# A graph attention network on one core: SP fetches one tile of 64 in each group of layer one row by row, and a store moves from SP's queue to ScalarE's

## The diff under test

The first tile of each group of layer one (index 0 of 64) is no longer gathered by POOL. VectorE writes the row numbers of these tiles to a buffer `singles`, which SP stores to DRAM. In the loop SP loads 128 row numbers per group, reads them into registers 32 at a time, and issues 128 DMAs of one row each into the buffer. TensorE waits for these and for the 63 gathers of POOL. The store of each chunk of layer two's table, and the store of the packed keys ahead of the loop, are issued from ScalarE's queue instead of SP's. `weight` shares its buffer with `z`.

```diff
@@ -573,6 +573,7 @@
     keys = tiles_of(room(BLOCKS * (P + 2)).bitcast(I32))
     node = tiles_of(room(BLOCKS * (P + 2)))
     field, loop, row = (tiles_of(room(BLOCKS * P)) for _ in range(3))
+    singles = tiles_of(room(BLOCKS * P).bitcast(I32))
     marks = room(3 * BLOCKS * P // 2).bitcast(BF16).rearrange("p (x b e) -> p x b e", x=3, b=BLOCKS)
 
     keys_in = [m.sem(f"keys_in{n}") for n in range(len(parts))]
@@ -582,6 +583,7 @@
     rows_out = m.sem("rows_out")
     places_out = m.sem("places_out")
     marks_in = m.sem("marks_in")
+    singles_out = m.sem("singles_out")
 
     def sync(sp):
         t = dram["keys"].tensor
@@ -591,6 +593,9 @@
 
     def sync_marks(sp):
         sp.wait_ge(rows_ready, len(parts))
+        for half in range(2):
+            sp.dma_start(dram["singles"].rearrange("(b t) e -> t b e", t=2)[half:half + 1],
+                         singles[half * ROWS:half * ROWS + 1, :, :]).then_inc(singles_out, 16)
         for half in range(2):
             for x in range(3):
                 sp.dma_start(keep["marks"][:, x, half::2, :], marks[half * ROWS:(half + 1) * ROWS, x]
@@ -634,6 +639,10 @@
             mine.did(v.scalar_tensor_tensor(out=row_now, in0=row_now, scalar=-1.0, in1=field_now,
                                             op0=ALU.add, op1=ALU.add))
             mine.did(v.tensor_tensor(loop_now, own, node_now[:, :, 1:2].to_broadcast([P, hi - lo, P]), ALU.subtract))
+            dve.wait_ge(step, mine.n - 1)
+            for half in range(2):
+                of = slice(half * ROWS, half * ROWS + 1)
+                mine.did(v.tensor_copy(singles[of, lo:hi, :], row[of, lo:hi, :]))
             mine.did(v.tensor_tensor(starts, own, node_now[:, :, 0:P], ALU.not_equal))
             mine.did(v.tensor_tensor(ends[:, :, ::-1], own, node_now[:, :, 2:P + 2], ALU.not_equal))
             mine.settle()
@@ -654,7 +663,8 @@
     def marked(eng):
         eng.wait_ge(marks_in, 16 * 6)
 
-    return {"sync": sync, "sync_marks": sync_marks, "tensor": tensor, "scalar": scalar, "vector": vector, "marked": marked}
+    return {"sync": sync, "sync_marks": sync_marks, "tensor": tensor, "scalar": scalar, "vector": vector, "marked": marked,
+            "singles_out": singles_out}
 
 
 def index_asked(nc, dram, keep, m, room, marks_of):
@@ -836,9 +846,9 @@
     def sync_keys(sp):
         sp.dma_start(keys, dram["keys"][1:1 + P * COLS].rearrange("(p c) -> p c", p=P)).then_inc(keys_in, 16)
 
-    def sync_packed(sp):
-        sp.wait_ge(packed_ready, 1)
-        sp.dma_start(dram["granules"].rearrange("(p g) e -> p (g e)", p=P), packed).then_inc(granules_out, 16)
+    def store_packed(act):
+        act.wait_ge(packed_ready, 1)
+        act.dma_start(dram["granules"].rearrange("(p g) e -> p (g e)", p=P), packed).then_inc(granules_out, 16)
 
     def gpsimd(pool):
         nc.gpsimd.iota(wanted[:, :], [[1, SHIFTS]], base=-1, channel_multiplier=PER_TILE,
@@ -878,6 +888,7 @@
         act.wait_ge(fields_ready, 1)
         nc.scalar.copy(nodes, node).then_inc(converted, 1)
         nc.scalar.copy(edges, edge).then_inc(converted, 1)
+        store_packed(act)
         act.wait_ge(bounds_ready, 1)
         for n in range(SHIFTS):
             act.wait_ge(spread, n + 1)
@@ -1010,7 +1021,7 @@
                                   ALU.arith_shift_right))
         dve.sem_inc(chosen_ready, 1)
 
-    return {"sync_keys": sync_keys, "sync_packed": sync_packed, "gpsimd": gpsimd, "fetch": fetch, "tensor": tensor,
+    return {"sync_keys": sync_keys, "gpsimd": gpsimd, "fetch": fetch, "tensor": tensor,
             "scalar": scalar, "vector": vector}
 
 
@@ -1146,9 +1157,9 @@
 
     table = dram["table2"].rearrange("(n b p) c -> p n b c", b=CHUNK, p=P)
 
-    def store(sp, n, c, slot=0):
-        sp.wait_ge(rows_copied, n + 2)
-        sp.dma_start(table[:, bass.ds(c, 1)].rearrange("p o b c -> p (o b) c"), rooms[slot][2][:, :, :]
+    def store(eng, n, c, slot=0):
+        eng.wait_ge(rows_copied, n + 2)
+        eng.dma_start(table[:, bass.ds(c, 1)].rearrange("p o b c -> p (o b) c"), rooms[slot][2][:, :, :]
                      ).then_inc(stored, 16)
 
     def first(eng, what):
@@ -1240,18 +1251,16 @@
     def loop_scalar(act, c):
         parts(act, c)
         copy_rows(act, c)
-
-    def loop_sync(sp):
-        with sp.Fori(0, EARLY) as c:
-            store(sp, c, c)
+        store(act, c, c)
 
     return {"first": first, "more_room": more_room,
-            "loop": {"tensor": loop_tensor, "vector": loop_vector, "scalar": loop_scalar, "sync": loop_sync},
+            "loop": {"tensor": loop_tensor, "vector": loop_vector, "scalar": loop_scalar},
             "tail": {"tensor": tail_tensor, "vector": tail_vector, "scalar": tail_scalar, "sync": tail_sync},
             "again": {"tensor": again_tensor, "vector": again_vector, "scalar": again_scalar, "sync": again_sync}}
 
 
-def sum_messages(nc, table, keep, marks, acc, heads, stage, rows, always, meanwhile=None, update=None, general=None):
+def sum_messages(nc, table, keep, marks, acc, heads, stage, rows, always, meanwhile=None, update=None, general=None,
+                 dram_singles=None):
 
 
 
@@ -1279,7 +1288,7 @@
         top = m.sbuf("top", [rows, heads, P])
         dst_score = m.sbuf("dst_score", [rows, heads, P])
         z = m.sbuf("z", [rows, heads, P])
-        weight = m.sbuf("weight", [rows, heads, P])
+        weight = z
         old = m.sbuf("old", [1, heads])
         factor = m.sbuf("factor", [1, heads])
         ps_scores = m.psum("ps_scores", [rows, both, P])
@@ -1311,6 +1320,12 @@
         onehot_ready = m.sem("onehot_ready")
         summed = m.sem("summed")
         added = m.sem("added")
+        alone = 1 if meanwhile else 0
+        if alone:
+            single_rows = m.sbuf("single_rows", [1, 2, P], I32)
+            list_in = m.sem("list_in")
+            single_landed = [m.sem("single_landed_even"), m.sem("single_landed_odd")]
+            sp_passed = m.sem("sp_passed")
         meanwhile = meanwhile(m, ps_sum, rows_now, rows_copied, added) if meanwhile else {}
         pairs = always // 2
         if update:
@@ -1360,7 +1375,7 @@
 
                     wait_alone(pool, summed, (2 * i + half + 1) * rows, pool_passed)
                     wait_alone(pool, rows_copied, 2 * i + half + 1, pool_passed)
-                    for r in range(half * rows, (half + 1) * rows):
+                    for r in range(half * rows + alone, (half + 1) * rows):
                         nc.gpsimd.indirect_dma_start(
                             fetched[:, r, :], None, table,
                             bass.IndirectOffsetOnAxis(ap=rows_now[:, r:r + 1], axis=0)).then_inc(landed[half], 16)
@@ -1379,7 +1394,24 @@
                 meanwhile["sync"](sp)
             if update:
                 update["first"](sp, "sync")
-                update["loop"]["sync"](sp)
+                sp.wait_ge(meanwhile["singles_out"], 32)
+
+                def two_groups(i):
+                    for half in range(2):
+                        sp.dma_start(single_rows[:, half, :], dram_singles[bass.ds(2 * i + half, 1), :]
+                                     ).then_inc(list_in, 16)
+                    wait_alone(sp, list_in, 32 * i + 32, sp_passed)
+                    for half in range(2):
+                        wait_alone(sp, summed, (2 * i + half + 1) * rows, sp_passed)
+                        for e in range(0, P, REG_BATCH):
+                            _, batch = nc.values_load_multi_w_load_instructions(
+                                single_rows[0:1, half, e:e + REG_BATCH], engines=[mybir.EngineType.SP], min_val=0,
+                                max_val=NODES, skip_runtime_bounds_check_because="rows are nodes or the one beyond")
+                            for n, at in enumerate(batch):
+                                sp.dma_start(fetched[e + n:e + n + 1, half * rows, :], table[bass.ds(at, 1), :]
+                                             ).then_inc(single_landed[half], 16)
+
+                each_run(sp, [(0, pairs)], two_groups)
                 update["tail"]["sync"](sp)
             if general:
                 for _ in in_general(sp, "sync"):
@@ -1395,7 +1427,9 @@
                 for half in range(2):
                     group = 2 * i + half
                     at = []
-                    wait_alone(pe, landed[half], (i + 1) * (16 * rows), pe_passed)
+                    if alone:
+                        wait_alone(pe, single_landed[half], (i + 1) * (16 * P), pe_passed)
+                    wait_alone(pe, landed[half], (i + 1) * (16 * (rows - alone)), pe_passed)
                     tiles = slice(half * rows, (half + 1) * rows)
                     for c in range(both):
                         t = nc.tensor.transpose(ps_scores[:, c, :], fetched[:, tiles, LOADS + c], ident[:, :])
@@ -1903,7 +1937,7 @@
          "user": a["L0_rec_user_emb"], "fc_w": a["L0_rec_fc_w"], "fc_b": a["L0_rec_fc_b"],
          "user_idx": a["r_user_idx"], "ctx_idx": a["r_context_idx"]}
```

(7 more changed lines are left out.)

## What the kernel has to compute

```python
def gat_conv(x, src, dst, W, att_src, att_dst, bias, heads):
    h = (x @ W).reshape(N, heads, Fout)
    a_s = jnp.einsum('nhc,hc->nh', h, att_src)
    a_d = jnp.einsum('nhc,hc->nh', h, att_dst)
    e = jax.nn.leaky_relu(a_s[src] + a_d[dst], NEG_SLOPE)
    m = jax.ops.segment_max(e, dst, num_segments=N)
    ex = jnp.exp(e - m[dst])
    denom = jax.ops.segment_sum(ex, dst, num_segments=N)
    alpha = ex / (denom[dst] + 1e-16)
    msg = h[src] * alpha[:, :, None]
    out = jax.ops.segment_sum(msg, dst, num_segments=N)
    return out.reshape(N, heads * Fout) + bias
N = service_emb.shape[0]                       # 12500 nodes, 200000 edges and a self-loop each
g = gat_conv(service_emb, src, dst, W1, att_src1, att_dst1, b1, heads=2)
g = gat_conv(jax.nn.elu(g), src, dst, W2, att_src2, att_dst2, b2, heads=1)
ctx = g[context_idx].reshape(2048, -1)         # context_idx: [2048, 3]
x = jnp.concatenate([user_emb[user_idx], ctx], axis=1)
return x @ fc_w + fc_b                         # [2048, 12500]
```

## Where the time went without the edit

| what | value |
|---|---|
| time, median of 3 runs | 3478.76 us (3477.21 to 3479.38) |
| the profiled execution's own time | 3477.79 us |
| its span | 3476.0 us |
| busy in the span: PE / PEld / DVE / ACT / POOL | 2002.0 / 1189.8 / 2561.7 / 160.3 / 1893.0 us |
| first gather of layer one is issued at | 468.28 us |
| TensorE starts the first group at | 581.57 us |

### Its profile

How to read it: one execution, slowest core, us unless ns; L and a number is a source line. 1 busy time by engine, 2 the same in 40 slices (tenths; PEclk the granted TensorE clock), 3 DMA queues, 4 the chain that set the end, 5 groups by cost and what they waited for, 6 DMA issues and landing times. The chain is left out here.

```text
span 3476.0 us, 35242 instructions
## 1 busy us (share of the span) xinstructions
PE 2002.0 (58%) x8007; PEld 1189.8 (34%) x8008; DVE 2561.7 (74%) x6020; ACT 160.3 (5%) x434; POOL 1893.0 (54%) x1960
## 2 busy tenths in 40 slices
PE   1221113555666555556566666655556146999999
PEld 1211101122332222223232232222223124888887
DVE  9999987777777777777877777777777355555554
ACT  0000002000000000000000000000000000000000
POOL 1410057777777777777777777777772763300000
PEclk6555555877778877777777778877777567999999
DMA  2100021111111111111111111111110116855544
GB/s 94 41 0 0 0 59 37 29 30 29 31 32 30 31 30 30 30 30 30 30 30 31 30 31 31 30 30 30 30 25 7 28 23 165 221 220 230 229 192 192
DMA packets 108045, 211.27 MB, mean 61 GB/s; under 512 B 60979, under 2 KB 64115, under 8 KB 95311
## 3 DMA queue, kind: packets, MB, share of 16 engines
q0 software_dynamic: 62016, 65.49, 12.8%
q1 hardware_dynamic: 44024, 127.19, 9.5%
q10 hardware_dynamic: 1808, 16.64, 1.3%
HBM read 94.65 MB, written 113.16 MB: 60 GB/s over the span
## 5 line engine op out<-in xcount | busy, mean ns | idle before, releaser
L1364 POOL DMA_INDIRECT layer_fetched<-table,layer_rows_now x1792 | 1734.0, 968 | 613.8 <-issue 545.5
L1422 PE MATMUL layer_ps_sum<-layer_onehot,layer_fetched 128*65 128x256 f32 (+1 forms) x3584 | 1172.8, 436 | 342.1 <-DVE layer_onehot L1586 281.7
L1586 DVE SCALAR_TENSOR_TENSOR layer_onehot<-layer_ps_weights,layer_places_now,layer_weights_now 128x256 f32<-128x256 f32 (+1 forms) x1792 | 827.3, 464 | 34.8 <-issue 33.7
L1422 PEld LDWEIGHTS layer_ps_sum<-layer_onehot,layer_fetched 128*65 128x65 f32 x3584 | 436.9, 153 | 955.8 <-DVE layer_onehot L1586 904.7
L1568 DVE TENSOR_TENSOR graph_acc<-graph_acc,layer_ps_sum 65x256 f32 (+1 forms) x1792 | 718.1, 401 | 49.9 <-PE layer_ps_sum L1422 29.5
L1817 DVE TENSOR_TENSOR dense_results<-dense_ps,dense_fc_b 128x500 f32<-128x500 f32 x400 | 271.4, 679 | 252.8 <-PE dense_ps L1872 252.8
L1872 PE MATMUL dense_ps<-dense_w_high,dense_x_low 128*128 128x500 f32 x800 | 312.8, 391 | 0.7 <-DVE dense_x_low L1804 0.7
L1872 PE MATMUL dense_ps<-dense_w_low,dense_x_high 128*128 128x500 f32 x800 | 312.0, 390 | 0.0
L1872 PE MATMUL dense_ps<-dense_w_high,dense_x_high 128*128 128x500 f32 x800 | 311.9, 390 | 0.0
L1401 PE MATMUL layer_ps_scores<-all_ident,layer_fetched 128*64 128x128 f32 (+1 forms) x112 | 29.5, 413 | 344.1 <-DMA layer_fetched<-table,layer_rows_now 344.1
L1498 DVE TENSOR_TENSOR layer_own_loop<-layer_ps_scores,graph_marks 64x256 f32<-64x256 f32 (+1 forms) x30 | 11.9, 398 | 251.9 <-PE layer_ps_scores L1401 251.9
(11 more groups left out here) (325 smaller groups left out, 1882.5 us busy)
## 6 DMA issues: line engine op xcount, KB each, us to landing
out<-dense_results SPq DMA_DIRECT2D x80, 1250.0 KB, 4.4
layer_fetched<-table,layer_rows_now POOLq DMA_INDIRECT x1792, 2.5
dense_raw<-in_L_rec_fc_w ACTq DMA_DIRECT2D x4, 2500.0 KB, 12.6
dense_fc_b<-in_L_rec_fc_b ACTq DMA_DIRECT2D x5, 1250.0 KB, 13.3
table<-sort_table SPq DMA_DIRECT2D x1, 3369.1 KB
table<-update_rows_now SPq DMA_DIRECT2D x24, 134.0 KB, 2.9
sort_nodes<-in_L_rec_service_emb SPq DMA_DIRECT2D x1, 3125.0 KB
sort_table<-in_L_rec_service_emb SPq DMA_DIRECT2D x1, 3125.0 KB
```

Source lines behind the costliest of these rows:

```text
L1364: nc.gpsimd.indirect_dma_start(fetched[:, r, :], None, table, bass.IndirectOffsetOnAxis(ap=rows_now[:, r:r + 1], axis=0)).then_inc(landed[ ...
L1422: nc.tensor.matmul(ps_sum[r % SLOTS][0:LOADS, 0:heads * P], fetched[:, half * rows + r, 0:LOADS], onehot[:, r % SLOTS].rearrange("p h c -> ...
L1586: v.scalar_tensor_tensor(out=onehot[:, r % SLOTS, :, :], in0=lane_close.unsqueeze(1).to_broadcast([P, heads, P]), scalar=places_now[:, r:r ...
```

## A guess before measuring

It took POOL's gathers to bound layer one, provided SP keeps up. From 3478.8 us it took off 33 us for 26 gathers and added 1 us for VectorE's copies: 3447 us, range 3438 to 3560 us.

## Measured

New time over old: 0.9908, so faster.

The changed kernel takes 3446.86 us (3445.38 to 3449.27, 4 runs) beside 3479.07 us for the kernel before on the same chip: a ratio of 0.9908, 95% interval [0.9896, 0.9919], 32.2 us faster. The profiled execution has a span of 3444.3 us (before 3476.0).

What follows compares the result with a forecast made beforehand.

Steps and rivals of the forecast that it cites:

- POOL sets the pace: Layer one: POOL's gathers set the period, about 80 us per group of 64; TensorE, VectorE and ScalarE are done sooner.
- The size: Layer one: one gather fewer on POOL saves 0.97 us plus 0.30 us of issue, 1.27 us per group.
- Times 26: Layer one: the 1.27 us saved counts in all 26 groups, 33 us, and everything behind the loop starts earlier by that.
- The first group: First group of layer one: SP starts near 497 us, done near 567 us, before POOL's gathers have landed at 581 us.
- VectorE's copies of the row numbers: Before layer one's first gather: copies of the singles delay it by perhaps half a microsecond; the sum adds 1 us.
- The slack behind POOL: TensorE waits 9.5 us a group for rows; POOL's savings shorten the period one for one until that is used up.
- SP keeps up: Layer one's loop: SP needs 0.5 us per row, 64 us, plus 6 us for lists and batches: 70 us of about 79.
- The stores are off the path: Stores on ScalarE's queue: they cost the path nothing, because ScalarE is nearly idle.
- The other side: Layer one: from 0.62 us per row SP sets the pace; 0.65 would end near 3710 us; slower given 0.30.

## Afterwards

### Why the prediction was right

The prediction was 3447 us; 3446.86 were measured. The main cause is the one it named: POOL's gathers set the period of a group in layer one, and 63 of them in place of 64 shorten it. The period fell from 80.39 to 79.01 us. The last group of layer one, 25 periods behind the first, started 33.3 us earlier, and the end came 32.2 us earlier. The mechanism was right. That the sum came within 0.2 us is luck: small terms that it did not have, told below, made up for each other, and the four runs alone lie between 3445.38 and 3449.27 us.

- **POOL sets the pace.** Shown by adding and taking away. With the whole change kept and only the 64th gather put back on POOL, the kernel took 3486.93 us beside 3481.1 for the kernel before: nothing of the gain was left. With 63 gathers and nobody fetching the first tile, it took 3449.12 us, the same as the change within the noise.
- **The size.** The prediction took 0.97 us of gather and 0.30 us of issue, 1.27 us, times 26 groups: 33 us. POOL's 26 gathers are gone from the trace (1792 to 1766). In the middle of layer one it issued 1275 gathers in 1600 us before and 1253 in 1570 us after (rows below): 1.255 and 1.253 us each. 64 of the one are 80.3 us and 63 of the other 78.9 us, the two periods. So the missing gather is 1.25 us; the 0.97 is a mean that also holds the first gathers, of up to 5.0 us. The other 0.13 us of the 1.38 is 63 gathers that are 2 ns shorter, and runs differ by as much: 1273 to 1277 gathers in 1600 us in five of them.
- **Times 26.** The first group gained nothing. VectorE's copies of the row numbers delayed the first gather by 0.5 us (468.28 to 468.78 us), as estimated, though the sum took 1 us for it; and from there to TensorE's start 63 gathers took 112.98 us, where 64 had taken 113.29. SP's rows are not the cause: where nobody fetched the first tile it was 113.15 us. At the end, about 1.7 us were given back between the last group of layer one (33.3 us earlier) and the gathers of layer two (31.5 us earlier: POOL's first one at 2660.70 us instead of 2692.22). Why was not tried.
- **The slack behind POOL.** TensorE waited 9.5 us a group for rows before, and the prediction had a shorter time of POOL count in full until these are used up. TensorE still waits 8.4 us a group, so the gain was not cut off by VectorE or TensorE. Whether all of the 9.5 us could be had is not shown: the change used 1.4.
- **SP keeps up.** The prediction estimated 0.5 us a row and 6 us for lists and batches, 70 us of 79. The mechanism was right; the row was cheaper and the loads dearer. Within a batch a row costs SP 0.42 us from start to start (20 rows in 8.29 us). A load of 32 registers costs 2.1 us, so the four of a group are 8.5 us. The 128 rows with three of the loads take 58.8 us, with the fourth 61 us; and SP waits 15.9 us a group for a free buffer, so with its lists it uses 63 us of 79.
- **The first group.** SP was to start near 497 us and be done near 567; it started at 501.58 us, and some 61 us later (half of 122.14 us for 256 rows) it was done with the first tile, before POOL's gathers landed at 581.8 us.
- **The stores are off the path.** With the moved stores and the shared buffer alone the kernel took 3480.29 us, ratio 0.9998 [0.9989, 1.0008].
- **The other side.** The prediction saw SP, not POOL, setting the pace from 0.62 us a row. That leaves out its own 6 us for lists and batches: 79 us less 6, over 128 rows, are 0.57 us; and 0.6 us a row makes 82.8 us a group, 2.8 above its 80, so 73 us over 26 groups where it says 80. Nothing hung on it, since a row cost 0.42 us. The limit is real, but a tile further: with two tiles of each group on SP the kernel took 4644.07 us; SP needs 125.3 us a group, and TensorE and POOL wait for it.

The DMA engines, which carry POOL's gathers and now SP's rows as well, were busy 18% of the time from 900 to 2500 us before and 19% from 900 to 2470 us after, so there was room; what was short was POOL's time:

```profile
900.00:2500.00 1600.00, 968.09 (x3638) 473.79 (x3638) 1243.74 (x3375) 54.73 (x180) 1211.76 (x1275) 0.78 0.18 30
```

```profile
900.00:2470.00 1570.00, 964.78 (x3636) 465.50 (x3636) 1241.61 (x3373) 54.74 (x180) 1188.27 (x1253) 0.79 0.19 31
```

(Columns: stretch and its length, busy time of PE, PEld, DVE, ACT and POOL, TensorE's granted clock, DMA share, GB/s; the kernel before, then after.) The Trainium skill's page "DMA: Bandwidth & Descriptors", section "Rules for kernel authors", says of spreading DMAs over several issuing engines that it doesn't help bandwidth, because they all run on the same 16 DMA engines, and only saves sequencer issue time. The runs agree with the saving: what the change gained, 1.38 us a group, is POOL's time at its gathers. That bandwidth can't be gained no run here shows.

### What to carry to other kernels

Where the timeline shows an engine issuing DMAs with nothing but issue between two, its time is the count of its DMAs times the price of one; each one handed to an idle queue is worth that price, as long as the wait of the next engine behind it isn't used up. Before handing over, multiply out what the idle queue needs for a whole period, with its register loads and the round trip for its lists, not the row DMAs alone: here one tile filled 63 of 79 us and was free, and with a second one the kernel took 4644 us in place of 3447. To see which part of a mixed change brought the time, put back the one suspected cost (a gather that nobody reads) and keep all else.

### What the runs showed of the hardware

- A DMA of one row with its address from a register costs SP 0.42 us: a register operation of 37 ns, a move of 29 ns and the DMA's 218 ns are in the trace, the rest lies between them.

```profile
L1411 SPq FUSED_REGOPS  x3328: 37/37/37, 501.4 to 2530.9; - x196
L1411 SPq MOVE layer_fetched<-table x3328: 29/29/37, 501.5 to 2531.0; - x196
L1411 SPq DMA_DIRECT2D layer_fetched<-table x3328: 217/218/297, 501.6 to 2531.1; - x196
```

- 128 rows cost POOL 1.25 us in one indirect DMA and SP 61 us row by row. The exchange pays only because SP's time was free. The Trainium skill's page "DMA: Bandwidth & Descriptors", section "Issuing engine by pattern", gives indirect transfers to GpSimd. At these prices that held here for all but the one tile of 64 that fitted into SP's idle time.
- Loading 32 registers from SBUF took SP 2.1 us, 5 rows' worth:

```profile
L1407 SPq TENSOR_LOAD <-layer_single_rows x104: 2025/2120/4056, 499.3 to 2516.3; - x104
```

- SP's issue did not slow down noticeably where it ran without a rest: 256 rows in 120.25 us with two tiles, 128 in 58.79 us with one, where it then waits.
